# Layer 0 of a graph network on one core: the product table is read into the ring in half units

## The chip, the cores and the metric

The kernel runs on one core of one Trainium2 chip. The metric is the device time of one execution in microseconds (us), the median of the runs; lower is better.

## The reference

Two message-passing layers over a graph of 6250 nodes and 100000 edges, in float32, each followed by a residual and a layer norm. The change touches layer 0 alone:

```python
tp = fctp_messages(node_features[col], edge_attr_tensor, W1, W2, W3, W4)
messages = tp @ Wm + bm
agg = segment_sum(messages, row, num_segments=N_NODES)
upd = concatenate([node_features, agg], axis=-1) @ Wu + bu
return node_features + upd
...
s1 = einsum('ea,eb,abc->ec', xs, es, W1)      # edge = node part x edge part x weights
s2 = einsum('eai,ebi,abc->ec', xv, ev, W2)
v1 = einsum('ea,ebi,abc->eci', xs, ev, W3)
v2 = einsum('eai,eb,abc->eci', xv, es, W4)
```

`col` (the destination list) is sorted, so the edges of one tile use nodes that lie close together. `row` is not sorted, so the messages have to be scattered.

## The kernel before

The front stage of layer 0 makes the message of every edge. It takes the part of the work that depends on the node alone out of the edge loop: for each block of 128 nodes TensorE multiplies the node features with the weights and ScalarE gathers the 32 x 160 products of each node in a tile `g` (`unit` L481, `take_unit` L579). The finished block, 2560 KB, is written to a table `products` in HBM (L602). The table is then read back in another layout: a **quad** is 4 nodes x 32 products on the 128 partitions, 160 numbers long, and a **unit** is 16 quads, so that a block of 128 nodes gives two units. `quad_ring` holds RING = 5 units in SBUF and, behind them, WRAP = 3 quads that repeat the ring's start for windows that run over its end.

An edge tile is 128 edges (there are 784, and a message row is 162 numbers, 648 B), a **pair** two tiles, a **batch** two pairs. For each pair TensorE (`expand` L520) multiplies a spread matrix, which VectorE has built (`build`), with the quads that the pair's edges may use: the matmuls of L540, then the two of L545, the last of which counts `expanded` up. ScalarE copies the bank to `message` (`copy_pair` L623, the copy is L631), and GpSimd scatters the message to its row in HBM (L459).

The order of the work is written out by hand. A block of the loop is 8 pairs, k = 0 to 7, and there are 49 blocks. On ScalarE each pair does `copy_pair` and then `take_unit` for the block of nodes three ahead. Three DMAs of a block go through ScalarE's queue, in this order: after the copy of pair k = 3 the read of a unit with an even number (`load_unit`, L610); after `take_unit` of k = 5 the write of a block of products (L602); after the copy of k = 7 the read of a unit with an odd number (L610). Every fifth unit has a second small read for the wrap right behind it (L612). Here the unit read at k = 3 is called the even one, the other the odd one.

TensorE waits for a whole unit just before the first pair that may use it: for the even unit ahead of pair k = 0 of the next block, for the odd one ahead of k = 4 of the next block (L527 to L530). It may run up to three pairs ahead of ScalarE's copies, since there are three banks. SyncE's queue brings edge features and node features, and in 25 of the blocks it also zeroes a part of `placed` (L424), at the first of the four batches of a chunk.

Of the kernel before, what the change touches and what calls it, by code (L numbers as in the profile page):

```python
# [222 lines left out]
def front_phase(nc, t, v):  # L223

    with ExitStack() as local:
# [12 lines left out]
        UNIT = NB // 2  # L238
        UNITS = 2 * FAST_BLOCKS
        RING = 5  # L240
        RING_QUADS = RING * UNIT
        WRAP = WINDOW - 1
        PARTS6 = 6

        ring = sb("quad_ring", [P, RING_QUADS + WRAP, D])
# [50 lines left out]
        g_out = [sem(f"g_out{k}") for k in range(2)]  # L296
# [3 lines left out]
        loaded, scaled, fc1_split, merged, cleared = sem("loaded"), sem("scaled"), sem("fc1_split"), sem("merged"), sem("cleared")  # L300
# [100 lines left out]
        with nc.Block() as block:  # L401
# [69 lines left out]
            def _(pe):  # L471
# [3 lines left out]
                def load_words(batch):  # L475
                    if batch >= BATCHES:
                        return
                    words[batch] = nc.values_load_multi_w_load_instructions(
                        v.places[:, ENTRY * batch:ENTRY * batch + BATCH], [mybir.EngineType.PE], min_val=0, max_val=2 ** 17 - 1,
                        skip_runtime_bounds_check_because="a word is a place and, FIELD bits up, a place or a column")[1]  # L480
# [38 lines left out]
                def expand(i, k):  # L519
                    pair = i * (CHUNK // 2) + k  # L520
                    batch, bank_now = pair // 2, p_pair[pair % len(p_pair)]
                    if pair == 0:
                        pe.wait_ge(tables_out, 48)
                        load_words(0)
                        for u in range(2):
                            pe.wait_ge(quads_in[u], 32 if u == 0 else 16)
                    if k % 4 == 0:  # L527
                        u = i * 2 + k // 4 + 2
                        if u < UNITS:
                            pe.wait_ge(quads_in[u % RING], (u // RING + 1) * (32 if u % RING == 0 else 16))  # L530
                    if pair % 2 == 1:
                        load_words(batch + 1)
                    pe.wait_ge(built, batch + 1)
                    if pair >= len(p_pair):
                        pe.wait_ge(copied, pair - len(p_pair) + 1)
                    for n in range(2):
                        q = pair % 2 * 2 + n
                        slot = nc.s_assert_within(words[batch][q] & (2 ** FIELD - 1), 0, RING_QUADS - 1, skip_runtime_bounds_check_because=OF_RING)
                        for j in range(WINDOW - 1):
                            pe.matmul(bank_now[:, n * D:n * D + D], spread[batch % SPREADS][:, j, q * P:q * P + P],  # L540
                                      ring[:, bass.ds(slot + j, 1), :].rearrange("p a b -> p (a b)"), start=(n == 0 and j == 0), stop=False)
                    m = pair % 2
                    slot = nc.s_assert_within(words[batch][2 * m] >> FIELD, 0, RING_QUADS + WRAP - 1, skip_runtime_bounds_check_because=OF_RING)
                    column = nc.s_assert_within(words[batch][2 * m + 1] >> FIELD, 0, D, skip_runtime_bounds_check_because=OF_RING)
                    pe.matmul(bank_now[:, bass.ds(column, D)], spread[batch % SPREADS][:, WINDOW - 1, m * P:m * P + P],  # L545
                              ring[:, bass.ds(slot, 1), :].rearrange("p a b -> p (a b)"), start=False, stop=True).then_inc(expanded, 1)
# [32 lines left out]
            @block.scalar  # L579
            def _(act):  # L580
                def take_unit(b, j):
                    if b >= FAST_BLOCKS:
                        return
                    n = b * PARTS6 + j
                    into, full = g[b % 2], p_unit[n % 2]
                    if j == 0 and b >= 2:
                        act.wait_ge(g_out[b % 2], b // 2 * 16)
                    act.wait_ge(units_full, n + 1)
                    eight = full[:].rearrange("p (h b c) -> p h b c", h=2, c=V)
                    if j < 4:  # L590
                        last = act.copy(into[:, 8 * j:8 * j + 8, 0:S], full[:].rearrange("p (b c) -> p b c", c=S))
                    elif j == 4:
                        for c in range(3):
                            act.copy(into[:, 8 + 8 * c:16 + 8 * c, S + 32 * c:S + 32 * c + 32], eight[:, 0, :, :])
                        last = act.copy(into[:, 0:8, S:S + 32], eight[:, 1, :, :])
                    else:
                        act.copy(into[:, 0:8, S + 32:S + 64], eight[:, 0, :, :])
                        last = act.copy(into[:, 0:8, S + 64:S + 96], eight[:, 1, :, :])
                    last.then_inc(units_taken, 1)
                    if j == PARTS6 - 1:  # L600
                        act.wait_ge(units_taken, n + 1)
                        act.dma_start(v.products[b * P:b * P + P, :], into[:].rearrange("p b d -> p (b d)")).then_inc(g_out[b % 2], 16)  # L602

                def load_unit(u):
                    if u >= UNITS:
                        return
                    b, at = u // 2, u % RING * UNIT
                    act.wait_ge(g_out[b % 2], b // 2 * 16 + 16)
                    quads = v.products.rearrange("(g n) (b c) -> (n b) g c", n=4, b=NB)
                    act.dma_start(ring[:, at:at + UNIT, :], quads[:, u * UNIT:u * UNIT + UNIT, :]).then_inc(quads_in[u % RING], 16)  # L610
                    if u % RING == 0:
                        act.dma_start(ring[:, RING_QUADS:, :], quads[:, u * UNIT:u * UNIT + WRAP, :]).then_inc(quads_in[0], 16)  # L612

                def spread_features(batch):
                    if batch >= BATCHES:
                        return
                    h = batch % 4
                    act.wait_ge(edges_in[h], batch // 4 * 32 + 32)
                    for n in range(1, 4):
                        last = act.copy(features[h][32 * n:32 * n + 32, :, :], features[h][0:32, :, :])  # L620
                    last.then_inc(features_spread, 1)

                def copy_pair(i, k):  # L623
                    pair = i * (CHUNK // 2) + k
                    tile, at = 2 * pair, 2 * pair % TILE_RING
                    if pair % 2 == 0:
                        for n in range(BATCH if tile >= TILE_RING else 0):
                            act.wait_ge(scattered[at + n], 16 * (tile // TILE_RING))
                        act.copy(message[:, at:at + BATCH, MW:RW], v.local[:, tile:tile + BATCH].unsqueeze(2))
                    act.wait_ge(expanded, pair + 1)  # L630
                    act.copy(message[:, at:at + 2, 0:D], p_pair[pair % len(p_pair)][:, 0:2 * D].rearrange("p (n d) -> p n d", n=2)).then_inc(copied, 1)  # L631
                    if pair % 2 == 1:
                        spread_features(pair // 2 + 4)
                    if k % 4 == 3:
                        load_unit(i * 2 + k // 4 + 4)

                def take(i, k):
                    if k < PARTS6:
                        take_unit(i + LEAD, k)

                for b in range(LEAD):
                    for j in range(PARTS6):
                        take_unit(b, j)
                    if b:
                        load_unit(2 * b - 2)
                        load_unit(2 * b - 1)
                for batch in range(4):
                    spread_features(batch)
                act.wait_ge(ones_set, 1)
                unrolled(act, PAIRS, CHUNK // 2, (0, copy_pair), (0, take))  # L650
# [217 lines left out]
def layer0(nc, t, v):  # L868
# [6 lines left out]
    with ExitStack() as local:  # L875
# [18 lines left out]
        part = [[apart[:, 2 * PIECE + PIECE // 2 * (3 * k + n):2 * PIECE + PIECE // 2 * (3 * k + n + 1)].bitcast(BF16) for n in range(3)] for k in range(2)]  # L894
# [22 lines left out]
        passed = v.sem("passed", local)  # L917
        edges_in, edges_before = v.edges_in, 32 * CHUNKS
        rows_in, scattered, placed_before = v.scattered[U:2 * U], v.scattered[0:U], 16 * CHUNKS
        zeroed, cleared, quads_before = v.quads_in[3], v.quads_in[4], 16 * 19  # L920
        idx_ready, idx_before = v.ids_spread, BATCHES
        prepared, prepared_before = v.slots_taken, BATCHES // 2
        messages, messages_before = v.expanded, PAIRS
# [1095 lines left out]
```

## Time and profile before

| what | value |
|---|---|
| median of 3 runs | 3087.31 us (3083.99 to 3092.35) |
| the profiled execution | 3088.24 us |
| its span, first to last instruction | 3086.5 us |
| TensorE matmul busy | 2578.0 us (84%) |
| TensorE weight load busy | 2273.2 us (74%) |
| VectorE busy | 1884.4 us (61%) |
| GpSimd busy | 1588.5 us (51%) |
| ScalarE busy | 1082.4 us (35%) |
| ScalarE's DMA queue (q10) | 262.22 MB, 25.4% of 16 engines' span |

The profile is of one execution. Its span is 1.7 us shorter than its own time, which counts what lies around the instructions as well. The front stage, which the change touches, fills about the first 1345 us; the rest is the sum over rows, the node update and layer 1. "Issue" in a row is idle time for which the profile shows no releaser. Busy shares are means over stages with different limits, so the stage itself has to be looked at.

### The profile page before, as it was taken

How to read it: one execution, taken by the hardware profiler on the slowest of the kernel's cores; microseconds unless marked ns; L12 is line 12 of the kernel's file. 1: busy time of each engine (PE TensorE's matmuls, PEld its weight loads, DVE VectorE, ACT ScalarE, POOL GpSimd, SP SyncE). 2: the span in 40 equal slices, each digit the busy share in tenths (PEclk: the TensorE clock that was granted, in tenths of full speed). 3: DMA queues.
4: the chain of work that ended last, by engine and by line, in shares of the span. 5: the costliest groups of instructions: out<-in, count | busy, mean ns of one | idle time of the engine just before them, and what ended most of it. 6: DMA issues, size and time to landing. Idle time of an engine off the chain costs nothing. (4 is left out here: it accounts for less than half of the span.)

```text
span 3086.5 us, 51473 instructions
## 1 busy us (share of the span) xinstructions
PE 2578.0 (84%) x15408; PEld 2273.2 (74%) x15408; DVE 1884.4 (61%) x5414; ACT 1082.4 (35%) x2570; POOL 1588.5 (51%) x1670
## 2 busy tenths in 40 slices
PE   4999998989888999869999578878888777778787
PEld 2777776777777777759999567777777777777786
DVE  7666666666666676537777445555555555556555
ACT  2555555555555565512222112121222112112221
POOL 1566565655666656530101355565555555555553
PEclk8999999999999999979999788898888889888888
DMA  6888898888888888747888522222222222222221
GB/s 207 282 300 287 293 309 282 297 289 289 271 266 266 268 279 269 238 151 252 283 279 291 161 61 67 67 68 75 65 66 64 62 79 64 64 68 77 66 66 49
DMA packets 416998, 558.64 MB, mean 181 GB/s; under 512 B 73393, under 2 KB 354848, under 8 KB 404133
## 3 DMA queue, kind: packets, MB, share of 16 engines
q10 hardware_dynamic: 217680, 262.22, 25.4%
q1 hardware_dynamic: 120406, 153.35, 15.5%
q0 software_dynamic: 78640, 139.64, 15.4%
q8 instruction: 146, 2.39, 0.3%
q14 instruction: 126, 1.03, 0.1%
HBM read 326.92 MB, written 228.11 MB: 180 GB/s over the span
## 5 line engine op out<-in xcount | busy, mean ns | idle before, releaser
L459 POOL DMA_INDIRECT placed<-message,slots_now x784 | 778.7, 993 | 544.7 <-ACT message L631 321.0
L1494 POOL DMA_INDIRECT f_y<-y_table,b_rec x782 | 769.4, 984 | 552.6 <-DVE f_msg L1573 323.6
L540 PEld LDWEIGHTS g_bank<-quad_ring,front_work 128*128 128x128 f32 x4704 | 669.4, 193 | 191.0 <-issue 187.1
L540 PE MATMUL g_bank<-quad_ring,front_work 128*128 x4704 | 747.0, 309 | 73.8 <-issue 51.5
L1693 PE MATMUL e_bank<-f_msg,f_hot 128*126 128x160 f32 x1564 | 354.8, 331 | 209.2 <-DVE f_msg L1573 180.4
L807 DVE SCALAR_TENSOR_TENSOR front_work<-g_bank,quarter_node,front_work 128x512 f32<-128x512 f32 x588 | 404.7, 744 | 173.0 <-issue 95.2
L1693 PEld LDWEIGHTS e_bank<-f_msg,f_hot 128*126 128x126 f32 x1564 | 272.4, 208 | 236.4 <-DVE f_msg L1573 203.5
L1688 PE MATMUL e_bank<-f_msg,f_hot 128*126 128x160 f32 x1564 | 382.0, 328 | 33.4 <-DVE f_msg L1573 22.7
L1774 ACT COPY block_sums<-e_bank 126x320 f32<-126x320 f32 x196 | 83.5, 426 | 845.0 <-PE e_bank L1688 404.4
L620 ACT COPY front_work<-front_work 32x512 f32<-32x512 f32 x588 | 362.4, 616 | 19.5 <-issue 10.2
L1677 PE MATMUL e_bank<-fc,b_hidden 100*128 100x192 f32 x1564 | 349.1, 345 | 14.8 <-issue 14.5
L1561 DVE TENSOR_TENSOR e_bank<-e_bank,own 128x6 f32<-128x6 f32 x195 | 33.4, 171 | 522.3 <-remote 341.3
L631 ACT COPY message<-g_bank 128x320 f32<-128x320 f32 x392 | 168.5, 433 | 464.0 <-remote 238.8
L1688 PEld LDWEIGHTS e_bank<-f_msg,f_hot 128*126 128x126 f32 x1564 | 292.3, 211 | 40.6 <-issue 39.3
L1677 PEld LDWEIGHTS e_bank<-fc,b_hidden 100*128 100x128 f32 x1564 | 288.1, 204 | 31.1 <-issue 23.9
L1549 DVE SCALAR_TENSOR_TENSOR f_hot<-count_row,b_column,b_rec 128x168 f32<-128x168 f32 x782 | 270.9, 387 | 0.5 <-issue 0.5
L1171 PE MATMUL z_bank<-big,work 128*128 128x161 f32 x1764 | 255.2, 303 | 18.2 <-DVE work L1086 17.8
L1171 PEld LDWEIGHTS z_bank<-big,work 128*128 128x128 f32 x1764 | 246.1, 191 | 18.5 <-DVE work L1086 17.9
L1573 DVE TENSOR_TENSOR f_msg<-e_bank,f_y 128x192 f32<-128x192 f32 x782 | 238.5, 345 | 0.0
L492 PE MATMUL g_bank<-w_first,x_alone 128*128 128x512 f32 x392 | 209.9, 622 | 24.9 <-DMA x_alone<-in_x_t 17.7
L1052 POOL DMA_DIRECT2D length_parts<-work x48 | 25.7, 542 | 332.6 <-ACT work L1266 332.5
L1570 DVE TENSOR_TENSOR f_msg<-e_bank,f_y 128x256 f32<-128x256 f32 x391 | 162.7, 416 | 51.2 <-remote 30.2
(251 smaller groups left out, 3291.7 us busy)
## 6 DMA issues: line engine op xcount, KB each, us to landing
products<-g ACTq DMA_DIRECT2D x49, 2560.0 KB
quad_ring<-products ACTq DMA_DIRECT2D x98, 1280.0 KB
big<-placed SPq DMA_DIRECT2D x49, 1458.0 KB, 7.0
b_lengths<-length_parts SPq DMA_DIRECT2D x294, 60.0 KB
placed<-zeros SPq DMA_DIRECT2D x24, 648.0 KB
front_work<-in_e_t SPq DMA_DIRECT2D x196, 64.0 KB
placed<-message,slots_now POOLq DMA_INDIRECT x784
f_y<-y_table,b_rec POOLq DMA_INDIRECT x782
```

Of the source, the lines that this page charges most:

```text
L459: pool.indirect_dma_start(v.placed[:, :], bass.IndirectOffsetOnAxis(slots_now[tile // SET % SLOT_SETS][:, tile % SET:tile % SET + 1], 0), ...
L492: last = pe.matmul(into[:], xs[j][:], wa[:], start=True, stop=True)
L540: pe.matmul(bank_now[:, n * D:n * D + D], spread[batch % SPREADS][:, j, q * P:q * P + P], ring[:, bass.ds(slot + j, 1), :].rearrange("p a ...
L620: last = act.copy(features[h][32 * n:32 * n + 32, :, :], features[h][0:32, :, :])
L807: dve.scalar_tensor_tensor(spread[batch % SPREADS][:, j, :], p_node[h % 2][:], v.quarter_node[:, j:j + 1], flat, ALU.is_equal, ALU.mult)
L1171: last = pe.matmul(p_agg[k % 2], hot[k % 2][:, j, :], placed_rows[k][:, j, 0:MW], start=(j == 0), stop=(j == ROWS - 1))
L1494: pool.indirect_dma_start(f_y[:, at, :], None, v.y_table[:, :], bass.IndirectOffsetOnAxis(b_rec[d % LOAD_RING][:, b % LOADED, 2 * c + n, 0 ...
L1549: dve.scalar_tensor_tensor(f_hot[:, r, :, :], v.count_row[:, 0:SUB].unsqueeze(1).broadcast_to([P, 4, SUB]), b_column[b % COLUMNS][:, j:j + 1],
L1573: last = dve.tensor_tensor(f_msg[:, r + n, :, S:D].rearrange("p g (i c) -> p g i c", i=3), w[:, n, 128:192].rearrange("p (g c) -> p g c", ...
L1677: last = pe.matmul(p_rad[pair % 3][:, 192 * n:192 * n + 192], b_hidden[b % HIDDEN_RING][:, 2 * c + n, :], v.fc2[:], start=True, stop=True)
L1688: return pe.matmul(p_acc[b % 2][0:3 * SUB, D:MSG], f_hot[:, r, 1:4, :].rearrange("p s n -> p (s n)"), f_msg[:, r, 1, :], start=(c == 0 and ...
L1693: return pe.matmul(p_acc[b % 2][0:3 * SUB, 0:D], f_hot[:, r, 0:3, :].rearrange("p s n -> p (s n)"), f_msg[:, r, 0, :], start=False, stop=F ...
```

## The change

`load_unit(u)` becomes `load_half(u, half)`, and a half is 8 quads, 640 KB. The first half goes out where the whole unit did, after the copies of k = 3 and k = 7. The second goes out two pairs later: after the copy of k = 5 for the even unit, after the copy of k = 1 of the next block for the odd one. The wrap read goes with the first half. Both halves count up the same semaphore, and TensorE waits for both at the pair at which it waited before. Before the loop, both halves are issued one behind the other.

```diff
                         for u in range(2):
-                            pe.wait_ge(quads_in[u], 32 if u == 0 else 16)
+                            pe.wait_ge(quads_in[u], 48 if u == 0 else 32)
                     if k % 4 == 0:
                         u = i * 2 + k // 4 + 2
                         if u < UNITS:
-                            pe.wait_ge(quads_in[u % RING], (u // RING + 1) * (32 if u % RING == 0 else 16))
+                            pe.wait_ge(quads_in[u % RING], (u // RING + 1) * (48 if u % RING == 0 else 32))
...
-                def load_unit(u):
-                    if u >= UNITS:
+                def load_half(u, half):
+                    if not 0 <= u < UNITS:
                         return
-                    b, at = u // 2, u % RING * UNIT
-                    act.wait_ge(g_out[b % 2], b // 2 * 16 + 16)
+                    b, part = u // 2, half * (UNIT // 2)
+                    at = u % RING * UNIT + part
+                    if half == 0:
+                        act.wait_ge(g_out[b % 2], b // 2 * 16 + 16)
                     quads = v.products.rearrange("(g n) (b c) -> (n b) g c", n=4, b=NB)
-                    act.dma_start(ring[:, at:at + UNIT, :], quads[:, u * UNIT:u * UNIT + UNIT, :]).then_inc(quads_in[u % RING], 16)
-                    if u % RING == 0:
-                        act.dma_start(ring[:, RING_QUADS:, :], quads[:, u * UNIT:u * UNIT + WRAP, :]).then_inc(quads_in[0], 16)
+                    first = u * UNIT + part
+                    act.dma_start(ring[:, at:at + UNIT // 2, :], quads[:, first:first + UNIT // 2, :]).then_inc(quads_in[u % RING], 16)
+                    if u % RING == 0 and half == 0:
+                        act.dma_start(ring[:, RING_QUADS:, :], quads[:, first:first + WRAP, :]).then_inc(quads_in[0], 16)
...
                     if k % 4 == 3:
-                        load_unit(i * 2 + k // 4 + 4)
+                        load_half(i * 2 + k // 4 + 4, 0)
+                    if k % 4 == 1 and pair >= 4:
+                        load_half(i * 2 + k // 4 + 3, 1)
...
                     if b:
-                        load_unit(2 * b - 2)
-                        load_unit(2 * b - 1)
+                        for u in (2 * b - 2, 2 * b - 1):
+                            load_half(u, 0)
+                            load_half(u, 1)
```

(The last line of the diff, not shown, sets the count that the next stage takes over from the semaphores to 32 a unit.)

ScalarE, the middle of a block, before: from the copy of pair k = 5 over the write of the products to the read of the odd unit behind the copy of k = 7. L631 is the copy of a pair, L620 spreads features, L597 and L598 take the last node products.

```order
L631 COPY message<-g_bank 128x2x160 [waits expanded]
L620 COPY front_work<-front_work 32x512 [waits edges_in2]
L620 COPY front_work<-front_work 32x512 x2
L597 COPY g<-g_bank 128x8x32 [waits units_full]
L598 COPY g<-g_bank 128x8x32
L602 DMA products<-g 128x5120 [waits units_taken]
L629 COPY message<-local 128x4 [waits scattered14,scattered15,scattered13,scattered12]
L631 COPY message<-g_bank 128x2x160 [waits expanded] x2
L620 COPY front_work<-front_work 32x512 [waits edges_in3]
L620 COPY front_work<-front_work 32x512 x2
L610 DMA quad_ring<-products 128x16x160 [waits g_out0]
```

The same place in the changed kernel, where L634 is the copy, L623 the spreading and L613 the read of a half:

```order
L634 COPY message<-g_bank 128x2x160 [waits expanded]
L623 COPY front_work<-front_work 32x512 [waits edges_in2]
L623 COPY front_work<-front_work 32x512 x2
L613 DMA quad_ring<-products 128x8x160
L597 COPY g<-g_bank 128x8x32 [waits units_full]
L598 COPY g<-g_bank 128x8x32
L602 DMA products<-g 128x5120 [waits units_taken]
L632 COPY message<-local 128x4 [waits scattered14,scattered15,scattered13,scattered12]
L634 COPY message<-g_bank 128x2x160 [waits expanded] x2
L623 COPY front_work<-front_work 32x512 [waits edges_in3]
L623 COPY front_work<-front_work 32x512 x2
L613 DMA quad_ring<-products 128x8x160 [waits g_out0]
```

The second half of the even unit now stands in the queue ahead of the write of the products, and only a first half follows the write at k = 7.

ScalarE, the start of the next block, in the changed kernel, from the copy of k = 0 to the take of k = 2; before, no DMA stood between these copies:

```order
L634 COPY message<-g_bank 128x2x160 [waits expanded]
L591 COPY g<-g_bank 128x8x64 [waits units_full,g_out0]
L634 COPY message<-g_bank 128x2x160 [waits expanded]
L623 COPY front_work<-front_work 32x512 [waits edges_in0]
L623 COPY front_work<-front_work 32x512 x2
L613 DMA quad_ring<-products 128x8x160
L591 COPY g<-g_bank 128x8x64 [waits units_full]
```

The read in it is the second half of the odd unit, behind the copy of k = 1. The rows of TensorE, VectorE, GpSimd and SyncE do not move.

## Rows read from the trace of the kernel before

**Rows 1.** Windows by stage: us, busy by engine, granted clock, DMA share, GB/s.
```profile
400.00:600.00 200.00, 180.57 (x1047) 144.12 (x1045) 130.39 (x286) 115.29 (x266) 120.27 (x123) 1.00 0.89 298
1000.00:1200.00 200.00, 184.30 (x1052) 147.17 (x1051) 137.15 (x312) 113.43 (x260) 120.16 (x123) 0.98 0.82 271
```

**Rows 2.** The page's groups: TensorE's matmuls on the ring, and their idle time.
```profile
L540 PE MATMUL g_bank<-quad_ring,front_work 128*128 x4704 | 747.0, 309 | 73.8 <-issue 51.5
```

**Rows 3.** All instructions on the ring: duration in ns least/median/most, first and last start.
```profile
L540 PE MATMUL g_bank<-quad_ring,front_work x4704: 296/299/635, 68.4 to 1343.7; 128*128 x196
...
L610 ACTq DMA_DIRECT2D quad_ring<-products x98: 366/366/7604, 37.3 to 1298.4; - x98
L612 ACTq DMA_DIRECT2D quad_ring<-products x20: 1635/3806/7868, 37.7 to 1275.4; - x20
...
  ACT message L631: 9.7, 9
```

**Rows 4.** ScalarE's timeline, one block: start, us, what, idle before it.
```profile
1088.81 0.34 ACTq L602 DMA_DIRECT2D products<-g  x1
...
1094.27 0.37 ACTq L610 DMA_DIRECT2D quad_ring<-products  x1
...
1097.50 0.44 ACT L631 COPY message<-g_bank 128x320 f32<-128x320 f32 x1
...
1106.85 0.37 ACTq L610 DMA_DIRECT2D quad_ring<-products  x1
...
1111.13 0.48 ACT L631 COPY message<-g_bank 128x320 f32<-128x320 f32 x1
...
1114.21 0.34 ACTq L602 DMA_DIRECT2D products<-g  x1
```

**Rows 5.** TensorE's timeline: first matmuls of pairs k = 4, 4 and 0.
```profile
449.43 1.89 PE L540 MATMUL g_bank<-quad_ring,front_work 128*128 x12 [1.27 <-issue]
...
1103.70 1.90 PE L540 MATMUL g_bank<-quad_ring,front_work 128*128 x12
...
1115.96 1.90 PE L540 MATMUL g_bank<-quad_ring,front_work 128*128 x12
```

**Rows 6.** Half-microsecond windows of that block, columns as in rows 1.
```profile
1097.50:1098.00 0.50, 0.50 (x3) 0.33 (x3) 0.47 (x2) 0.47 (x3) 0.12 (x1) 1.00 0.52 103
1098.00:1098.50 0.50, 0.50 (x6) 0.50 (x5) 0.50 (x1) 0.50 (x1) 0.50 (x1) 1.00 1.06 335
...
1102.50:1103.00 0.50, 0.50 (x3) 0.13 (x1) 0.50 (x4) 0.00 (x0) 0.20 (x2) 1.00 0.66 238
...
1107.50:1108.00 0.50, 0.50 (x6) 0.50 (x5) 0.47 (x3) 0.49 (x2) 0.47 (x1) 1.00 0.18 31
1108.00:1108.50 0.50, 0.50 (x5) 0.50 (x5) 0.22 (x2) 0.50 (x1) 0.50 (x1) 1.00 0.68 124
1108.50:1109.00 0.50, 0.50 (x6) 0.47 (x4) 0.23 (x1) 0.49 (x2) 0.28 (x1) 1.00 0.87 206
1109.00:1109.50 0.50, 0.21 (x2) 0.00 (x0) 0.50 (x2) 0.47 (x2) 0.41 (x1) 1.00 0.86 237
1109.50:1110.00 0.50, 0.18 (x1) 0.18 (x2) 0.50 (x2) 0.50 (x3) 0.50 (x1) 1.00 1.14 290
1110.00:1110.50 0.50, 0.50 (x3) 0.45 (x4) 0.50 (x2) 0.50 (x3) 0.06 (x1) 1.00 1.01 329
1110.50:1111.00 0.50, 0.50 (x4) 0.14 (x2) 0.50 (x2) 0.50 (x3) 0.05 (x1) 1.00 1.13 361
...
1113.00:1113.50 0.50, 0.50 (x7) 0.50 (x5) 0.00 (x0) 0.50 (x1) 0.20 (x1) 1.00 0.78 274
...
1115.00:1115.50 0.50, 0.50 (x6) 0.47 (x4) 0.50 (x1) 0.25 (x1) 0.50 (x1) 1.00 1.91 801
```

**Rows 7.** Timeline of another block: zeroing DMA, copy of k = 5, a wrap read.
```profile
612.09 0.43 SPq L424 DMA_DIRECT2D placed<-zeros  x1
...
613.37 0.48 ACT L631 COPY message<-g_bank 128x320 f32<-128x320 f32 x1
...
622.31 3.79 ACTq L612 DMA_DIRECT2D quad_ring<-products  x1
...
626.28 0.20 ACT L629 COPY message<-local 128x4 f32<-128x4 f32 x1 [2.06 <-issue]
```

**Rows 8.** The page's DMA issues: count, KB each.
```profile
placed<-zeros SPq DMA_DIRECT2D x24, 648.0 KB
```

More of the change, by code:

```diff
@@ L919, in layer0 @@
         rows_in, scattered, placed_before = v.scattered[U:2 * U], v.scattered[0:U], 16 * CHUNKS
-        zeroed, cleared, quads_before = v.quads_in[3], v.quads_in[4], 16 * 19
+        zeroed, cleared, quads_before = v.quads_in[3], v.quads_in[4], 32 * 19
         idx_ready, idx_before = v.ids_spread, BATCHES
```

## Prediction

> **What bounds the kernel now.** I read the windows by stage first. In the front stage TensorE's matmuls are busy 180.57 and 184.30 us of each 200 us and the DMA engines 0.89 and 0.82 [rows 1]: both are nearly full, and every other engine has room. The stage runs from 68.4 to 1343.7 us [rows 3], 26.0 us for each of the 49 blocks. Then I asked where TensorE idles on the ring's matmuls: 73.8 us, 51.5 of it "issue", for which the profile names no engine [rows 2]. That is 1.05 us a block. In the timeline one place of it is pair k = 4, the first that uses the odd unit, at 449.43 behind 1.27 us [rows 5].
>
> Why there? The order of DMAs in ScalarE's queue answers it. The write of the products is issued at 1088.81, the odd read at 1094.27 [rows 4]. But the read's traffic starts only at 1098.0 (103, then 335 GB/s), 3.7 us after its issue, and fades in the window 1102.5 to 1103.0; TensorE starts the pair at 1103.70 [rows 5, 6]. The even read, in an empty queue, starts 1.1 us after its issue at 1106.85: 31 GB/s in the window to 1108.0, then 124. So the odd read queues behind the write, and the write, the odd read and pair k = 4 form a loop that comes round about as fast as TensorE can work: 1088.81 to 1114.21 between two writes, 25.4 us [rows 4]. A block has almost no slack for a later transfer.
>
> **The change, part by part.** Nothing in the computation changes, and TensorE still needs both halves at the same pair. What can change the time is when the last half lands.
>
> *Even unit.* The second half is issued at the copy of k = 5, 1111.13, and TensorE starts pair k = 0 at 1115.96 [rows 4, 5]: 4.83 us. The half needs
> - 1.1 us from issue to traffic, as the even read has now;
> - its own transfer. Lower bound: half of the whole even read, which runs from 1108.0 to about 1113.3 [rows 6], 5.3 / 2 = 2.65 us. Upper bound: such a read starts slowly from an empty queue, 124, 206, 237, 290, 329 GB/s in the five windows to 1110.5, 593 KB in 2.5 us [rows 6]. Of that the scatter takes about 51 GB/s (784 tiles of 128 x 648 B over the stage's 1275 us), which leaves 465 KB for the read. The other 190 KB of the half's 655 KB, at 361 - 51 = 310 GB/s, take 0.6 us more: 3.1 us;
> - 0.7 us from the end of traffic to TensorE, as at 1103.0 and 1103.70 [rows 5, 6]; this is an upper bound.
>
> Together 4.45 to 4.9 us against 4.83: -0.4 to +0.1 us. In a block with nothing beside it the half just makes it, and I charge 0.1 us. But SyncE's zeroing DMA, 648 KB, is issued at 612.09, just ahead of the copy of k = 5 at 613.37 [rows 7, 8], so it moves beside this half. By bounds it adds 0 (already through) to 1.8 us (all of it first, at 361 GB/s); I take 0.9, the two sharing. Against the mean margin of 0.2 to 0.3 that leaves TensorE about 0.6 us late. There are 25 such DMAs.
>
> *The write.* The half now stands ahead of the write in the queue. Its traffic ends 3.75 to 4.2 us after 1111.13, at 1114.9 to 1115.3; the write starts at about 1115.0 now, 801 GB/s in the window from there [rows 6]. So it is pushed by 0 to 0.3 us, and by about 0.6 us beside a zeroing DMA. The odd unit comes after it and shifts by the same.
>
> *Odd unit.* Its second half is issued at the copy of k = 1, 1097.50, still before the first half's traffic starts at 1098.0 [rows 4, 6]. The halves flow one behind the other and end when the whole did. Here the two pairs of distance do nothing.
>
> These delays are not added: at k = 4 the later one counts, about 0.6 us in 25 blocks and 0.1 in 24, so 15 + 2 = **+17 us**. The idle time there (1.05 us a block at most [rows 2]) hides a late even unit, but not a late odd one, which is pushed by the same amount.
>
> *The wrap reads.* A DMA right behind a large read holds ScalarE: 20 times, median 3.806 us [rows 3], and the next copy came 2.06 us late at 626.28 [rows 7]. Behind a half, fewer packets are ahead of it. Of 20 x 3.8 = 76 us of ScalarE, TensorE feels little: it waited for ScalarE's copies 9.7 us in all [rows 3]. Between 0 and 9.7 I take **-4 us**.
>
> *Issues.* 98 more DMAs at 0.366 us [rows 3] lie beside the three copies of L620 that ScalarE has queued at that point: nothing. If they did not, 98 x 0.37 = 36 us of ScalarE would be uncovered, on an engine that is busy 115 of 200 us [rows 1]. Ahead of the loop the same bytes go through the same queue: nothing.
>
> Sum: +17 - 4 = +13 us. The profiled execution took 3088.24 us, the median of the runs shown is 3087.31; a difference of 0.9 us that does not matter here. The forecast is **3100 us**, slower by 0.4%. About 0.3%, 9 us, is what a measurement of this kernel can tell from no change.
>
> One rule would put the even half elsewhere. The Trainium skill, "DMA: Bandwidth & Descriptors", section "Anatomy of one DMA", fits a transfer (there of the GpSimd path) as 2.0 us and its bytes at 436 GB/s. By it a half takes 3.5 us, an estimate, TensorE's margin becomes over a microsecond, and the sum is the -4 us of the wrap reads. The same fit gives 5.0 us for a whole unit, while the even read needs some 6.4 us from 1106.85 to 1113.3 [rows 4, 6]; so I hold to the rows.
>
> **The rivals.**
>
> *No change, 3084 us.* If a half takes the lower 2.65 us, and the zeroing DMA is through before it, the even unit lands 0.4 us early everywhere, the write is not pushed, and only the -4 us are left. For: the clean block has that margin, and a DMA issued 1.3 us ahead [rows 7] has a start. Against: DMA engines at 0.82 to 0.89 [rows 1]. The fit named above leads to the same time.
>
> *Faster, 3067 us.* The wrap stalls hold more than TensorE's own row tells. One of two wrap units is odd, and at 622.31 its stall kept ScalarE from the next copy until 626.28, 2.06 us of them idle [rows 7]. If each of 10 such stalls passes to the block, and a half leaves none of it, that is 10 x 2.06 = 20 us. It decides if TensorE runs out of its three banks while ScalarE is held. For: a block has no slack. Against: 9.7 us in all [rows 3].
>
> *Much slower, 3133 us.* A half pays the slow start of an empty queue each time, and its tail: then the upper 3.1 us grow by some 0.9 us in all blocks, with or without zeroing. The even unit is 1.0 us late, the write as much, and the loop of write, odd read and k = 4 passes it on in each of about 46 blocks: +46 us. For: 593 KB in 2.5 us is far from 361 GB/s. Against: that start is already in the 3.1 us. The Trainium skill's "DMA: Bandwidth & Descriptors", "Rules for kernel authors", asks for 1 MiB or more in a DMA for most bandwidth: the whole unit is over that, the half under it.
>
> **How the numbers follow.** The forecast has 0.42, no change 0.26, faster 0.18, much slower 0.14. About a quarter of the forecast's own spread (+4 to +30 us) lies within 9 us of no change, and a little of the faster case. So: faster by over 0.3% 0.16, within 0.3% 0.37, slower by over 0.3% 0.47. The range leaves out the far end of the faster case and the top of the steep one: 3072 to 3133 us. The likeliest case alone spans 3091 to 3117 us.
>
> **What would show it.** In the profile after, idle time of TensorE ahead of pair k = 0, which has none at 1115.96 now, above all in the blocks with a zeroing DMA, put down to "issue" or to the ring's DMA. The write's traffic should follow its issue by more than the 0.8 us of 1114.21 to 1115.0. The odd unit's two halves should flow without a gap. The wrap reads (now L615) should hold ScalarE less than 3.806 us. After the front stage nothing should differ. The forecast is wrong if k = 0 never waits, or if the front stage ends no later than now.

## The result, and the profile after

The changed kernel takes **3121.77 us** (median of 10 runs, 3101.61 to 3133.06), the kernel before 3085.65 us beside it (10 runs, 3074.66 to 3102.75). The ratio is **1.0104 [1.0075, 1.0133]**: by it about 32 us slower (the two medians lie 36 us apart). The forecast was 3100 us, slower by 13 us, in a range of 3072 to 3133 us. The direction was right; the loss is two and a half times as large.

The page after, its span, the busy times and the group of [rows 2]:

```profile
span 3103.1 us, 51571 instructions
...
PE 2582.4 (83%) x15408; PEld 2286.6 (74%) x15408; DVE 1884.1 (61%) x5414; ACT 1092.4 (35%) x2570; POOL 1584.9 (51%) x1670
...
L540 PE MATMUL g_bank<-quad_ring,front_work 128*128 x4704 | 764.3, 314 | 109.0 <-issue 68.5
```

This profiled execution took 3104.83 us, 17 us under the median of its runs; a second profile of the same kernel (below) has a span of 3119.2 us, near it. TensorE's idle time ahead of the ring's matmuls has risen from 73.8 to 109.0 us, and the same 4704 matmuls are busy 17.3 us longer (314 ns in the mean for 309 [rows 2]). All instructions on the ring, as in [rows 3]:

```profile
L540 PE MATMUL g_bank<-quad_ring,front_work x4704: 296/299/632, 72.0 to 1365.9; 128*128 x196
...
L613 ACTq DMA_DIRECT2D quad_ring<-products x196: 366/366/6279, 34.7 to 1325.5; - x196
L615 ACTq DMA_DIRECT2D quad_ring<-products x20: 601/1338/4942, 35.3 to 1296.8; - x20
...
  ACT message L634: 29.0, 15
  DMA quad_ring<-products: 8.0, 11
```

The front stage lasts 1293.9 us, 18.6 more than before, and starts 3.6 us later. The wrap reads hold ScalarE 1.338 us in the median, where it was 3.806. But TensorE waits longer for ScalarE's copies (29.0 us, it was 9.7) and for the ring's DMA (8.0, it was 2.3). The windows of [rows 1]:

```profile
400.00:600.00 200.00, 177.32 (x1008) 143.65 (x1009) 131.69 (x290) 112.04 (x251) 119.15 (x120) 0.97 0.86 285
1000.00:1200.00 200.00, 182.29 (x1065) 146.50 (x1064) 137.96 (x314) 115.27 (x264) 124.45 (x125) 1.00 0.84 275
```

From 400 to 600 us, where zeroing DMAs run, fewer matmuls get through (1008 for 1047) and the granted clock is 0.97, not 1.00. From 1000 to 1200 us there are no zeroing DMAs, and nothing is lost.

**One late half.** ScalarE's and SyncE's timeline after, a block with a zeroing DMA: the even unit's second half, the zeroing DMA, the write, and then TensorE's pairs k = 0, 1 and 2:

```profile
604.12 0.40 ACTq L613 DMA_DIRECT2D quad_ring<-products  x1
...
604.51 0.43 SPq L424 DMA_DIRECT2D placed<-zeros  x1
...
607.40 0.34 ACTq L602 DMA_DIRECT2D products<-g  x1
...
610.55 1.89 PE L540 MATMUL g_bank<-quad_ring,front_work 128*128 x12 [0.54 <-DMA quad_ring<-products]
...
615.47 2.55 PE L540 MATMUL g_bank<-quad_ring,front_work 128*128 x12 [1.89 <-issue]
...
620.42 1.90 PE L540 MATMUL g_bank<-quad_ring,front_work 128*128 x12
```

And the same pairs of the kernel before, in the block of [rows 7]:

```profile
616.45 0.34 ACTq L602 DMA_DIRECT2D products<-g  x1
...
617.74 1.90 PE L540 MATMUL g_bank<-quad_ring,front_work 128*128 x12
...
621.61 1.89 PE L540 MATMUL g_bank<-quad_ring,front_work 128*128 x12 [0.85 <-issue]
```

Pair k = 0 starts 3.15 us after the write's issue; before it was 1.29. The releaser is named: the ring's DMA. Then pair k = 1 comes 4.92 us later, not 3.87, and its 12 matmuls take 2.55 us instead of 1.89. The reason for the last is in windows of the same block after (columns as in rows 1, the clock is the third number from the end):

```profile
614.00:615.00 1.00, 0.00 (x0) 0.00 (x0) 0.00 (x0) 0.98 (x2) 0.70 (x2) 1.00 0.94 399
615.00:616.00 1.00, 0.53 (x4) 0.54 (x5) 0.91 (x2) 0.97 (x4) 0.86 (x1) 1.00 0.95 398
616.00:617.00 1.00, 1.00 (x8) 1.00 (x7) 1.00 (x2) 0.28 (x1) 0.45 (x1) 0.77 1.18 480
617.00:618.00 1.00, 1.00 (x5) 1.00 (x5) 1.00 (x4) 0.00 (x0) 0.70 (x2) 0.50 0.60 205
618.00:619.00 1.00, 1.00 (x4) 0.69 (x3) 0.96 (x3) 0.41 (x1) 1.00 (x1) 0.50 1.13 357
619.00:620.00 1.00, 1.00 (x2) 0.00 (x0) 1.00 (x2) 0.96 (x3) 0.73 (x1) 0.52 1.17 404
620.00:621.00 1.00, 1.00 (x6) 0.67 (x6) 0.90 (x4) 0.96 (x3) 0.96 (x1) 1.00 0.92 266
```

After the stall the granted clock drops to 0.50 (the lower level, 1.2 GHz) and comes back at 620. In the block of before it stays at 1.00 throughout. The prediction had no such step.

**Where in the stage.** The write of block 3, 28 and 48 of the products (counted from 0), before and after, from ScalarE's timeline. Between the first two lie 25 blocks with 24 zeroing DMAs, between the last two 20 blocks without one:

```profile
91.35 0.34 ACTq L602 DMA_DIRECT2D products<-g  x1
...
747.47 0.34 ACTq L602 DMA_DIRECT2D products<-g  x1
...
1269.50 0.34 ACTq L602 DMA_DIRECT2D products<-g  x1
```

```profile
94.60 0.34 ACTq L602 DMA_DIRECT2D products<-g  x1
...
770.77 0.34 ACTq L602 DMA_DIRECT2D products<-g  x1
...
1290.91 0.34 ACTq L602 DMA_DIRECT2D products<-g  x1
```

So 676.17 us for the 25 blocks instead of 656.12 (+20.1), and 520.14 instead of 522.03 (-1.9) for the 20; the way to the first write is 3.3 us longer. The windows between these times split the 25 blocks:

```profile
91.35:747.47 656.12, 592.61 (x3414) 474.41 (x3413) 434.76 (x971) 371.59 (x850) 397.53 (x400) 0.99 0.88 294
```

```profile
94.60:770.77 676.17, 606.60 (x3402) 492.71 (x3401) 434.32 (x971) 379.55 (x850) 396.14 (x401) 0.96 0.85 286
```

TensorE is busy 14.0 us longer, at a clock of 0.96 for 0.99 and with a dozen fewer matmuls in the window, and idle 6.1 us longer (69.6 for 63.5). The table does the same for the runs told of below. "Falls" counts the stretches in which ring matmuls took over 0.45 us instead of 0.30.

| kernel | us per block, the 25 | us per block, the 20 | falls in the 25 | PE busy in the 25, us | PE idle in the 25, us |
|---|---|---|---|---|---|
| before | 26.24 | 26.10 | 2 | 592.6 | 63.5 |
| after | 27.05 | 26.01 | 16 | 606.6 | 69.6 |
| after_again | 27.36 | 26.15 | 16 | 607.3 | 76.6 |
| even_only | 26.94 | 26.20 | 13 | 603.1 | 70.4 |
| odd_only | 26.14 | 25.97 | 3 | 588.3 | 65.1 |
| no_space | 26.34 | 25.93 | 6 | 595.1 | 63.3 |
| one_pair | 25.94 | 25.83 | 3 | 590.9 | 57.7 |
| whole_late | 29.37 | 28.06 | 23 | 626.5 | 107.7 |
| zero_later | 26.65 | 26.15 | 10 | 600.8 | 65.5 |
| zero_later_before | 26.69 | 26.07 | 8 | 598.9 | 68.3 |
| words_early_before | 26.60 | 26.23 | 12 | 599.1 | 65.8 |
| words_early_after | 26.30 | 25.91 | 4 | 584.8 | 72.7 |

All 16 falls of after in the 25 blocks begin at pair k = 1; in the 20 blocks without zeroing it has 3, as many as before. The profiled executions of the two words_early kernels were the fastest of their runs, 11 and 12 us under the medians.

The lower clock is not a matter of the profiled executions alone. Each run comes with its mean granted clock over the whole execution. Its median is 0.918 in after_again and 0.916 in even_only, where the kernel before, timed beside them, has 0.923 and 0.922. In no_space, odd_only and one_pair, which lose nothing (below), it is 0.922 or 0.923.

### The profile page after: what moved, and what is told of

Same layout as the page of the kernel before. It is cut to its first block and busy times, and to the rows that moved or that the text cites. A ratio compares the mean times of both kernels' runs of the same rounds, so it can differ in the third digit from the quotient of the medians.

```text
span 3103.1 us, 51571 instructions
## 1 busy us (share of the span) xinstructions
PE 2582.4 (83%) x15408; PEld 2286.6 (74%) x15408; DVE 1884.1 (61%) x5414; ACT 1092.4 (35%) x2570; POOL 1584.9 (51%) x1670
## 5 line engine op out<-in xcount | busy, mean ns | idle before, releaser
L540 PE MATMUL g_bank<-quad_ring,front_work 128*128 x4704 | 764.3, 314 | 109.0 <-issue 68.5
L540 PEld LDWEIGHTS g_bank<-quad_ring,front_work 128*128 128x128 f32 x4704 | 685.6, 196 | 223.4 <-issue 220.8
L623 ACT COPY front_work<-front_work 32x512 f32<-32x512 f32 x588 | 362.4, 616 | 20.2 <-issue 10.8
L634 ACT COPY message<-g_bank 128x320 f32<-128x320 f32 x392 | 167.2, 428 | 508.1 <-PE g_bank L545 332.2
L492 PE MATMUL g_bank<-w_first,x_alone 128*128 128x512 f32 x392 | 210.3, 623 | 20.4 <-DMA x_alone<-in_x_t 16.8
L1576 DVE TENSOR_TENSOR f_msg<-e_bank,f_y 128x256 f32<-128x256 f32 x391 | 162.6, 416 | 57.2 <-remote 20.1
```

Of the source, the lines that this page charges most:

```text
L492: last = pe.matmul(into[:], xs[j][:], wa[:], start=True, stop=True)
```

## The experiments

Each was timed in five rounds beside the kernel before. A ratio is against that kernel; where the edit is to the changed kernel, compare with 1.0104.

**Is it the number of DMAs?** no_space issues both halves of a unit at once, at k = 3 and k = 7:

```diff
                         load_half(i * 2 + k // 4 + 4, 0)
-                    if k % 4 == 1 and pair >= 4:
-                        load_half(i * 2 + k // 4 + 3, 1)
+                        load_half(i * 2 + k // 4 + 4, 1)
```

> Both halves of every unit are issued one behind the other where the whole unit went out before (after the copies of k = 3 and k = 7); the 98 more DMAs and the semaphore counts stay. Theory A (the second half of the even unit, issued two pairs later, lands late at pair k = 0): the loss goes, ratio to the kernel before 0.998 to 1.003. Theory B (twice as many transfers cost something by themselves, on ScalarE or in the DMA queue): ratio stays at 1.007 to 1.013.

3088.46 us, 0.9990 [0.9972, 1.0008]. The loss is gone: 98 more DMAs and halves of 640 KB cost nothing by themselves. The Trainium skill, "DMA: Bandwidth & Descriptors", section "Rules for kernel authors", wants 1 MiB or more in a DMA for most bandwidth; this run does not show a loss below that size.

**Which unit is late?** even_only spaces the even unit alone, odd_only the odd unit alone; the other unit's halves go out together.

```diff
-                    if k % 4 == 1 and pair >= 4:
+                        if k == 7:
+                            load_half(i * 2 + k // 4 + 4, 1)
+                    if k == 5:
                         load_half(i * 2 + k // 4 + 3, 1)
```

> Only the even unit's second half goes out two pairs later (after k = 5); the odd unit's halves go out together after k = 7. Theory A: the whole loss stays, ratio 1.008 to 1.013, and pair k = 0 to k = 1 takes about 4.8 us as in the changed kernel instead of 3.85. Theory C (the odd unit's second half between the copies of the next block costs the time): ratio within 0.997 to 1.003.

```diff
-                    if k % 4 == 1 and pair >= 4:
+                        if k == 3:
+                            load_half(i * 2 + k // 4 + 4, 1)
+                    if k == 1 and pair >= 4:
                         load_half(i * 2 + k // 4 + 3, 1)
```

> Only the odd unit's second half goes out two pairs later (after k = 1 of the next block); the even unit's halves go out together after k = 3. Theory A: ratio 0.997 to 1.003, since the odd halves flow one behind the other after the write anyway. Theory C: ratio 1.007 to 1.013.

even_only: 3127.61 us, 1.0116 [1.0090, 1.0141], the whole loss. odd_only: 3090.50 us, 0.9993 [0.9977, 1.0009], none of it. The group of [rows 2] in the page of even_only, and then of odd_only:

```profile
L540 PE MATMUL g_bank<-quad_ring,front_work 128*128 x4704 | 761.4, 313 | 112.9 <-issue 62.3
```

```profile
L540 PE MATMUL g_bank<-quad_ring,front_work 128*128 x4704 | 741.0, 308 | 57.4 <-issue 32.9
```

**How late is too late?** one_pair issues the second halves one pair earlier, at k = 4 and k = 0; whole_late takes the kernel before and issues the even unit, undivided, at k = 5.

```diff
-                    if k % 4 == 1 and pair >= 4:
+                    if k % 4 == 0 and pair >= 4:
```

> The changed kernel with the second halves one pair after the first instead of two (after the copies of k = 4 and k = 0). The even unit's second half gets about 2.4 us more. Theory A (the even second half lands late): the loss goes, ratio 0.997 to 1.003, and pair k = 0 to k = 1 takes 3.9 us again. If the distance between the halves as such, or the second half's place among ScalarE's copies, costs the time: ratio 1.007 or more.

```diff
-                    if k % 4 == 3:
-                        load_unit(i * 2 + k // 4 + 4)
+                    if k in (5, 7):
+                        load_unit(i * 2 + k // 4 + 3 + k // 7)
```

> The kernel before with the even unit unsplit, but issued after the copy of k = 5 instead of k = 3. Theory A, as a matter of dose: the whole read takes 5.3 us instead of the half's 2.7 to 3.1, so pair k = 0 is some 2.3 us later than in the changed kernel in all 46 blocks, and the write behind it is pushed as far: ratio 1.03 to 1.05. If splitting matters and not the landing: ratio about 1.000.

one_pair: 3090.91 us, 0.9996 [0.9972, 1.0021]. whole_late: 3211.05 us, 1.0386 [1.0353, 1.0420]. The group of whole_late names the ring's DMA itself:

```profile
L540 PE MATMUL g_bank<-quad_ring,front_work 128*128 x4704 | 792.9, 322 | 187.8 <-DMA quad_ring<-products 121.2
```

One pair earlier and the half is in time; with twice the bytes at the same place the loss is nearly four times as large, and there it falls on the blocks without zeroing too (28.06 us).

**Is it the zeroing DMA?** zero_later issues it at the last batch of a chunk instead of the first, in the changed kernel; zero_later_before does so in the kernel before.

```diff
-                        if h == 0 and 1 <= c <= CLEAR_PIECES:
+                        if h == 3 and 1 <= c <= CLEAR_PIECES:
```

> The changed kernel with the 25 zeroing DMAs moved from the first to the last of the four batches of a chunk, away from the even unit's second half. Theory A with its term for the zeroing (0.7 us in 25 blocks, 17 us): ratio 1.003 to 1.007 instead of 1.010, and blocks with a zeroing DMA as long as those without. If the half is late whatever lies beside it: ratio stays 1.009 to 1.013. The zeroing may cost something at its new place too, beside the reads at k = 3.

> The kernel before with the zeroing DMAs moved from the first to the last batch of a chunk. If what the same move gave in the changed kernel came from the late half alone: ratio 0.998 to 1.002. If the zeroing also slowed the kernel before at its old place: ratio 0.995 to 0.998.

zero_later: 3113.52 us, 1.0067 [1.0041, 1.0093]. zero_later_before: 3097.13 us, 1.0019 [1.0001, 1.0036]. The new place costs something itself: 26.69 us a zeroing block in the kernel before, 26.65 in the changed one. So with the zeroing DMA moved the change costs some 15 us by the two ratios, about half of the 32 us. The zeroing blocks are also the first 25 of the stage, so the place in the stage could be the cause instead; the packets speak for the zeroing DMA, but not for it alone. In blocks 3 to 25 the even unit's second half lands 5.46 us after its issue in after and 4.86 in zero_later; in the later blocks it is 4.25 and 4.32. The idle time ahead of k = 0 in the early blocks falls from 0.35 to 0.11 us. What holds the half back by the other 0.5 us is not shown. The forecast that blocks with a zeroing DMA would be as long as those without did not come true (26.65 and 26.15 us). The two profiles do not show where the 15 us lie: they are only 7.8 us apart, 3.7 of them ahead of the first write and 3.6 behind the last. The one of zero_later_before was 6.4 us above the median of its runs.

**Does the wait act through the load of the words?** The profile's trace shows register loads (`load_words`), one for each batch. They run in TensorE's sequencer, the part that issues its matmuls. The one that falls into the write of the products takes 3.4 us, the others mostly 0.33 to 1.1. Before, it starts 0.09 us after pair k = 0 in the mean of 41 blocks; after, 0.77 us, and k = 1 comes right behind its end (0.39 and 0.37 us). In the zeroing blocks alone it starts 1.16 us after k = 0, 0.12 before. words_early moves it ahead of the ring wait, in the kernel before and in the changed one:

```diff
+                    if pair % 2 == 0:
+                        load_words(batch + 1)
                     if k % 4 == 0:
...
-                    if pair % 2 == 1:
-                        load_words(batch + 1)
```

> The kernel before with TensorE's load of the next batch's words (a TENSOR_LOAD of its sequencer, 3.4 us while the products are being written) moved from the odd pair to the even pair ahead of it, in front of the wait for the ring. Theory D (the step from pair k = 0 to k = 1 is set by that load, issued inside the write): the load now falls ahead of the write's traffic and takes under 1.1 us, pair k = 0 to k = 1 takes 3.4 us instead of 3.85, ratio 0.985 to 0.997. If the load is hidden or other work sets the step: ratio 0.998 to 1.002.

> The same move of the words' load in the changed kernel. Theory D (most of the loss is not the wait for the half itself, 0.2 us a block, but that the sequencer, held by it, reaches the words' load 0.7 us later): with the load in front of the wait most of the loss goes, ratio to the kernel before 0.99 to 1.003, within 0.004 of the same move in the kernel before. If the late half and the pushed write cost the time by themselves: ratio at least 0.008 above that of the same move in the kernel before.

words_early_before: 3106.88 us, 1.0050 [1.0031, 1.0069]. This was a miss: it was to be faster. The step from k = 0 to k = 1 did fall, from 3.85 to 2.86 us, so the load sets that step. But the next, k = 1 to k = 2, rose to 5.1, and 10 of its 12 falls of the clock begin at k = 2. It is not the load that holds k = 2: there it takes 0.69 us in the mean. TensorE stands at the matmul that spreads the ids (L517), which waits until VectorE has built the spread matrix (L810). TensorE's waits in the kernel before, and then in words_early_before (us in total, times, longest):

```profile
PE g_bank L517 <- DVE front_work L810: 19.9, 29, 2.1
```

```profile
PE g_bank L517 <- DVE front_work L810: 42.7, 38, 3.0
```

words_early_after: 3108.00 us, 1.0066 [1.0041, 1.0090], only 0.0016 above it, within the uncertainty of either; the ratio itself, which was to be 0.99 to 1.003, missed. So with the load ahead of the wait the change costs little more. That does not show that its loss passes through the load. The half is as late there as in the changed kernel (5.67 us from issue to landing in the zeroing blocks), TensorE waits no less for the ring's DMA (18.4 us; 8.0 and 17.7 in the two profiles of the changed kernel), and the step from k = 1 to k = 2 shrinks, to 4.32 us in those blocks where words_early_before has 5.12: the delay may as well be hidden behind the wait for VectorE. It is not shown why the load is slow beside the write.

**Is it the write, pushed back by the half?** write_last moves the write of the products behind the read at k = 7, in the kernel before (`write_block` holds the two lines that `take_unit` had); write_last_k4 also moves the even read to k = 4.

```diff
                         take_unit(i + LEAD, k)
+                    if k == 7:
+                        write_block(i + LEAD)
```

> The kernel before with the write of the products moved behind the odd read (after k = 7 instead of k = 5). Theory E (the order in ScalarE's queue sets the loop: write, odd read, pair k = 4): the odd read lands some 3 us earlier, no pair k = 4 waits for it, ratio 0.985 to 0.997. Against it: the even read at k = 3 now waits on ScalarE for the write to land (write over about 16 us after k = 7, k = 3 comes after 12.7), which may hold the copies: ratio up to 1.02.

```diff
-                    if k % 4 == 3:
-                        load_unit(i * 2 + k // 4 + 4)
+                    if k in (4, 7):
+                        load_unit(i * 2 + k // 7 + 4)
...
+                    if k == 7:
+                        write_block(i + LEAD)
```

> As write_last, with the even read issued after k = 4 instead of k = 3, so that ScalarE does not wait for the write. Theory E: ratio 0.985 to 0.997, unless the whole even read (about 7.1 us to TensorE's start) no longer fits into the 7.3 us from the copy of k = 4 to pair k = 0, in which case it loses as the changed kernel does: 1.00 to 1.01.

write_last: 3116.63 us, 1.0091 [1.0059, 1.0123]. write_last_k4: 3118.14 us, 1.0100 [1.0072, 1.0128]. Both were to be faster and were slower; the second alternative of each expectation came. In write_last ScalarE stands before L591, the first copy into `g`, for 86.3 us in all with no releaser named, up to 8.9 at a time (18.4 in all before); in write_last_k4 the even read lands late, and TensorE waits 66.0 us for the ring's DMA, 2.3 before. Neither run isolates the later write, so they do not show what the push of the write by the change costs by itself.

**The same kernel again**, for a second profile:

> The changed kernel once more, for a second trace of it beside the others. Ratio 1.008 to 1.013 again. If the loss sits in the blocks with a zeroing DMA, those are 0.5 us or more longer than the others in this trace too; if every block carries it, the two kinds differ by less than 0.3 us and both are 0.4 us or more longer than in the kernel before.

3124.92 us, 1.0106 [1.0079, 1.0134]. Against the kernel before, its profile has +3.0 us up to the first write, +27.8 in the 25 blocks, +1.0 in the 20, and +0.9 behind: 32.7 us, the size that the timing gives. The first profile has +3.3, +20.1, -1.9 and -4.9: 16.6 us. The falls are as many (16); what differs in the 25 blocks is idle time (76.6 for 69.6 us).

None of these beats the kernel before; one_pair, odd_only and no_space equal it.

## Why the prediction was right in direction and short in size

*The even half lands late beside a zeroing DMA, and just makes it otherwise.* Right, with more to spare in the other blocks than the 0.2 to 0.3 us that were taken. From the packets in the trace, 43 blocks of after: without zeroing the half is in 4.26 us after its issue in the mean, and TensorE starts k = 0 another 1.61 us later, so it mostly waits for something else. With zeroing it takes 5.43 us, and k = 0 follows 0.80 us behind. The zeroing DMA adds 1.17 us; 0.9 was taken, within 0 to 1.8. The charge of 0.1 us for the other blocks was nothing: -0.09 and +0.05 us in the two profiles. The step from k = 0 to k = 1 grows there too, from 3.90 to 4.30 us in the first profile, and the block wins it back.

*The size of that delay: 0.6 us in 25 blocks, 15 us.* **This is the term that failed.** A zeroing block lost 0.81 and 1.12 us in the two profiles, 20 and 28 us in all. The idle time ahead of k = 0 in such a block, 0.35 and 0.59 us where it was 0.03, is not far from the 0.6 us, but that is partly luck. The 4.83 us from the copy of k = 5 to k = 0 came from one block; in the mean of the kernel before they are 4.53 us in 23 zeroing blocks and 5.04 in 20 others, and with 4.53 the prediction's own sum gives some 1.0 us. The failed step is that the prediction passed the delay through the loop one for one. The traces show two things behind it. TensorE's sequencer stands at the ring wait, so it comes to the words' load late and the step from k = 0 to k = 1 grows from 3.85 to 4.78 us in the mean, to 5.27 in the zeroing blocks of the first profile. Some of that comes back (k = 3 to 4 falls from 4.06 to 3.55, k = 5 to 6 from 3.70 to 3.26, where idle time was). And the longer idle time there is followed by the lower clock: 16 falls where there were 2. Of the 20.1 us of the first profile 14.0 are longer busy time and 6.1 idle time; of the second profile's 27.8, 14.7 and 13.1. The 15 us forecast are a sum of idle time alone; the clock's part is missing in them altogether.

*No time added for the write and the odd unit.* The write was pushed, beside a zeroing DMA twice as far as forecast: its traffic starts 2.32 us after its issue in those blocks, 1.14 before; elsewhere it is not pushed (0.98 and 0.96). What that costs by itself is not shown, since it is pushed in even_only too (2.18 us), where the half is late as well. The odd unit adds nothing: even_only, where its halves go out together, has the whole loss, and odd_only, where they stand two pairs apart, none (0.9993).

*The wrap reads, -4 us.* The stall did shrink, 3.806 to 1.338 us. But TensorE's waits for ScalarE, which were to shrink with it, rose from 9.7 to 29.0 us. In odd_only and no_space, where the wrap reads are short as well and no half is late, they are 16.8 and 19.3 us; so part of the rise goes with the late half, and what the rest comes from is not shown.

*Issues, nothing.* Right inside the loop (no_space). *Ahead of the loop, nothing*: a miss, +3 us. The first ring matmul starts at 72.0, not 68.4, and it does so in odd_only (72.1) and no_space (74.1) too, which lose nothing in all.

*The rivals.* No change fell: the half that "makes it" does so only in clean blocks. Faster fell with the wrap reads. Much slower had the time nearer (3133), but the wrong mechanism: it wanted the loss in all blocks, and the 20 without zeroing lost nothing. The fit of the Trainium skill, "DMA: Bandwidth & Descriptors", section "Anatomy of one DMA", gave 3.5 us for a half as an estimate; the trace has 4.26 us undisturbed and 5.43 us beside the zeroing DMA, and the measurement decides.

**What stays open.** Why TensorE's load of the words is slow beside the write; how much of the loss passes through that load, and how much through the pushed write; the part of the loss left in zero_later; and why the last pair of the stage starts its last ring matmul 5.4 to 5.9 us after its first in the two profiles of after, 1.5 us before. That each fall of the clock is caused by the idle time ahead of it is read from where it begins (k = 1 in the changed kernel, k = 2 in words_early_before, k = 0 in write_last_k4, each time behind the stall), and was not tried by itself.

## What to carry to other kernels

When a transfer is split to spread it out, ask of the last part alone when it lands against the wait that needs it, and do so in the block where other traffic lies beside it: here 1.2 us of delay beside such traffic went with a loss of 1%, and with the second halves one pair earlier there was none. A delay of TensorE is not passed on one for one: look at what its sequencer does behind the wait, and read the granted clock behind each longer stall, where half or more of the loss may lie in matmuls that merely run slower. Matmuls above their usual duration, counted in both kernels, name the blocks.

## What was not expected of the hardware

- A stall of 1.89 us at k = 1 was followed by a granted clock of 0.50 from about 616.5 to 620.0 us, and two matmuls of L492 in it took 1.83 us instead of 1.02. With a stall of 0.85 us at the same place in the kernel before, it stayed at 1.00.
- A register load of TensorE's sequencer takes 3.4 us in the mean while the products are being written, 0.40 to 1.07 us in the means of the other three of a block. VectorE's takes 1.86 us in that batch, 0.58 to 0.65 in the others.
- A small read right behind a large one in ScalarE's queue holds that engine 3.8 us behind a unit and 1.3 us behind half a unit, in the median of 20 each.
